# Adding the last graph's residual on TensorE, under the transposed maximum

**Profiler page.** The page is one execution under the profiler, slowest core; times in us unless marked ns, Lnnn a source line. Parts: engine busy times, 40 slices in busy tenths (PEclk is TensorE's granted clock), DMA queues, the critical chain, the costliest instruction groups (busy, mean ns, idle before and its releaser), DMA issues. The chain is left out here.

```text
span 216.1 us, 3947 instructions
## 1 busy us (share of the span) xinstructions
PE 204.6 (95%) x947; PEld 152.5 (71%) x947; DVE 192.8 (89%) x411; ACT 171.2 (79%) x464; POOL 177.6 (82%) x230
## 2 busy tenths in 40 slices
PE   6989999999999999999999999999999999999950
PEld 2667756777777777777778777777778777777740
DVE  1696979999999999999999999999989999999782
ACT  0958598888888898889898898889889898887511
POOL 4248789998999989898999989898998989896702
PEclk9999999999999999999999999999999999999997
DMA  5999999999997999999999989999999954101011
GB/s 159 238 322 294 323 288 280 270 292 200 263 186 223 181 229 243 192 194 166 277 159 311 206 190 228 217 247 190 230 169 248 211 121 100 49 0 49 5 49 49
DMA packets 60086, 42.39 MB, mean 196 GB/s; under 512 B 2786, under 2 KB 51810, under 8 KB 60064
## 3 DMA queue, kind: packets, MB, share of 16 engines
q1 hardware_dynamic: 42192, 32.35, 66.8%
q10 hardware_dynamic: 17728, 9.54, 23.7%
q0 software_dynamic: 144, 0.26, 0.5%
HBM read 37.94 MB, written 4.19 MB: 195 GB/s over the span
## 5 line engine op out<-in xcount | busy, mean ns | idle before, releaser
L666 POOL TENSOR_TENSOR a_lo<-a,a_hi 128x512 fp32r<-128x512 f32 x45 | 58.2, 1310 | 1.1 <-ACT a_hi L339 1.1
L347 ACT ACTIVATE at_hi<-at 128x512 fp32r<-128x512 f32 x60 | 37.3, 625 | 8.8 <-DVE at L478 8.7
L339 ACT ACTIVATE a_hi<-a 128x512 fp32r<-128x512 f32 x64 | 40.0, 627 | 1.8 <-issue 1.7
L478 DVE STREAM_TRANSPOSE at<-blocks 128x512 f32<-128x512 f32 x60 | 39.1, 691 | 0.0
L674 POOL TENSOR_TENSOR at_lo<-at,at_hi 128x512 fp32r<-128x512 f32 x30 | 38.3, 1299 | 0.0
L523 DVE TENSOR_TENSOR best<-rel_ps,best 128x512 f32<-128x512 f32 x47 | 32.2, 686 | 3.6 <-DVE best L523 0.5
L399 ACT ACTIVATE o<-t,shift,rstd 128x128 f32<-128x128 f32 x62 | 25.5, 483 | 5.1 <-POOL shift L773 5.1
L520 DVE SCALAR_TENSOR_TENSOR best<-rel_ps,c_col,best 128x512 f32<-128x512 f32 x32 | 24.0, 749 | 3.9 <-PE rel_ps L810 1.4
L808 PE MATMUL y_ps<-at_hi,x_hi 128*128 128x512 f32 x58 | 24.0, 414 | 0.1
L383 ACT ACTIVATE sum_rows<-z_ps,masks 128x128 fp32r<-128x128 f32 x64 | 20.4, 384 | 3.5 <-PE z_ps L804 2.6
L484 DVE TENSOR_TENSOR at_lo<-at,at_hi 128x512 fp32r<-128x512 f32 x28 | 23.1, 864 | 0.0
(11 more groups left out here) (139 smaller groups left out, 509.8 us busy)
## 6 DMA issues: line engine op xcount, KB each, us to landing
a<-in_adj_dram SPq DMA_DIRECT2D x29, 512.0 KB, 6.6
blocks<-in_adj_dram SPq DMA_DIRECT2D x30, 256.0 KB, 8.8
blocks<-in_adj_dram ACTq DMA_DIRECT2D x30, 256.0 KB, 9.7
xs<-in_x_dram SPq DMA_DIRECT2D x30, 128.0 KB, 9.3
out_dram<-o SPq DMA_DIRECT2D x30, 128.0 KB, 3.8
a<-in_adj_dram ACTq DMA_DIRECT2D x4, 128.0 KB, 5.5
a<-in_adj_dram SPq DMA_DIRECT2D x4, 128.0 KB, 4.8
a<-in_adj_dram ACTq DMA_DIRECT2D x1, 512.0 KB, 9.8
```

What stands on the lines that cost most here:

```text
L339: act.activation(a_hi[g % 2][:, j, :], a[g % 3][:, j, :], ACT.Copy, accum_out=sums[g % 2][:, j:j + 1]).then_inc(a_hi_done[j], 1)
L347: act.activation(at_hi[g % 2][:, k, :], at[g % 2][:, k, :], ACT.Copy, accum_out=sums[g % 2][:, C + k:C + k + 1]).then_inc(at_hi_done, 1)
L478: dve.transpose(at[g % 2][:, k, :], blocks[g % 3][:].rearrange("p i (h k e) -> p k i h e", k=C, e=2)[:, k]).then_inc(at_tr, 1)
L666: pool.tensor_tensor(a_lo[g % 2][:, SPLIT_Z.index(j), :], a[g % 3][:, j, :], a_hi[g % 2][:, j, :].bitcast(F32), ALU.subtract).then_inc(a_l ...
```

**Timings so far.**

| what | value |
| --- | --- |
| time, median of 3 runs | 218.72 us (218.28 to 218.97) |
| the profiled execution: its own time | 217.99 us |
| the profiled execution: span of the core | 216.1 us |
| TensorE (PE) busy | 204.6 us, 95% |
| VectorE (DVE) busy | 192.8 us, 89% |
| GpSimd (POOL) busy | 177.6 us, 82% |
| ScalarE (ACT) busy | 171.2 us, 79% |
| VectorE busy between 207.60 and 209.50 us | 1.75 us of 1.90 |
| TensorE busy between 207.60 and 209.50 us | 0.90 us of 1.90 |
| TensorE busy after 209.50 us | 0.00 us |

**Reference program.**

```python
def _layernorm(x, axis=-1, eps=1e-05):
    m = jnp.mean(x, axis=axis, keepdims=True)
    v = jnp.var(x, axis=axis, keepdims=True)
    return (x - m) / jnp.sqrt(v + eps)

A_fwd = [A1, A2, shifted]                       # A1 = A2 = adj
A_list = A_fwd + [jnp.swapaxes(a, 1, 2) for a in A_fwd]
A_list.append(eye)
A = jnp.stack(A_list, axis=0)
HW = (jnp.einsum('bnf,rfo->rbno', features, W[:, :F])
      + jnp.einsum('rd,rdo->ro', W_edges, W[:, F:])[:, None, None, :])
AHW = jnp.einsum('rbnm,rbmo->rbno', A, HW)
out = jnp.max(AHW, axis=0) + b

x = _layernorm(x + out, axis=-1)
```

**Modification.** In the last graph TensorE multiplies `xb` by the identity into the half's PSUM bank, and the transposes of the maximum are added onto it there. The two sums into `t` on VectorE are gone; the statistics, the normalization on ScalarE (first half) and that on VectorE (second half) read the PSUM bank. The other 15 graphs are as before.

```diff
@@ normalize (ScalarE)
                 for j in chunks:
-                    act.activation(o[g % 2][:, j, :], t[:, j, :], ACT.Identity, bias=shift[:, j:j + 1],
+                    summed = t[:, j, :] if g + 1 < GRAPHS else half_back(j // 2)[:, j % 2]
+                    act.activation(o[g % 2][:, j, :], summed, ACT.Identity, bias=shift[:, j:j + 1],
                                    scale=rstd[:, j:j + 1]).then_inc(o_done, 1)
@@ finish_half (VectorE)
                 dve.wait_ge(back_tr, g + 1 + h)
-                dve.wait_ge(xb_done, g + 1)
-                after(dve, o_done, C * g)
-                dve.tensor_tensor(t[:, chunks, :], half_back(h),
-                                  xb[g % 2][:, chunks, :], ALU.add).then_inc(t_done, 1)
-                dve.wait_ge(t_done, g + 1 + h)
                 dve.wait_ge(mean_done, C * g)
                 for j in range(2 * h, 2 * h + 2):
-                    dve.bn_stats(stats[:, j, :], t[:, j, :]).then_inc(stats_done, 1)
+                    dve.bn_stats(stats[:, j, :], half_back(h)[:, j % 2]).then_inc(stats_done, 1)
@@ the last normalization (VectorE)
             for j in LAST_ON_VECTOR:
-                dve.tensor_scalar(o[1][:, j, :], t[:, j, :], mean_var[:, j, 0:1], rstd[:, j:j + 1],
+                dve.tensor_scalar(o[1][:, j, :], half_back(j // 2)[:, j % 2], mean_var[:, j, 0:1], rstd[:, j:j + 1],
                                   ALU.subtract, ALU.mult).then_inc(o_last_done, 1)
@@ transpose_half_back (TensorE)
                 g = GRAPHS - 1
+
+                pe.wait_ge(t_done, g)
+                pe.wait_ge(xb_done, g + 1)
+                if h == 1:
+                    pe.wait_ge(max_done, maxima(g, len(X_RELS)))
+                pe.matmul(half_back(h), ident, xb[g % 2][:, 2 * h:2 * h + 2, :], start=True, stop=False)
                 pe.wait_ge(max_done, maxima(g, NR - len(Y_RELS) - 1 + len(Y_RELS) * (h + 1)))
-                pe.wait_ge(t_done, g)
                 for j in range(2 * h, 2 * h + 2):
-                    op = pe.transpose(half_back(h)[:, j - 2 * h], best_by_chunk[:, j * P:(j + 1) * P], ident)
+                    op = pe.matmul(half_back(h)[:, j - 2 * h], best_by_chunk[:, j * P:(j + 1) * P], ident,
+                                   is_transpose=True, start=False, stop=j % 2 == 1)
                 op.then_inc(back_tr, 1)
```

**Outcome.** New time over old: 0.9948, so faster.

| | before | after |
| --- | --- | --- |
| median time, 22 runs each | 218.79 us | 217.94 us |
| lowest time | 218.20 us | 217.19 us |
| ratio after to before, 95% interval | | 0.9948 (0.9924 to 0.9972) |

The kernel is faster by 0.52% with an interval of 0.28 to 0.76%; the medians are 0.85 us apart. (The ratio leaves out the longest, disturbed runs; the medians hold all.)

The account below looks back on a forecast made before the run. The prediction took VectorE's serial instructions in the last graph's tail as the bound, with GpSimd limiting a little. Its sum was 218.72 - 0.85 + 0.12 = 217.99 us, predicted as 218.0 us, range 217.4 to 218.7.

Parts of the forecast that it names:

- The forecast net gain: Last graph's tail: some 0.85 us of gain reach the end, less 0.12 us for reading PSUM.
- Each sum holds the chain: VectorE's tail, last graph: each removed residual sum delays the statistics behind it 0.44 us; without both, last variance 0.88 us earlier.
- GpSimd would take 0.03 us of it back: Last graph's tail: GpSimd's first-half work ends at 211.01 us, second power otherwise ready at 211.00; some 0.85 us reach the end.
- The plain f32 products: TensorE, last graph: one added product per half, estimated 0.51 us for 256 columns; neither should be waited for.
- Reading PSUM costs 0.12 us: Last graph's tail: four statistics and two normalizations reading PSUM may cost up to a few hundredths each, 0.12 us in all.
- The other side: Last graph: TensorE takes twice as long, second half arrives about 211.4 us, statistics 0.7 us later, 219.4 us; slower: chance 0.08.

**Why the prediction was right.**

The main cause of the gain is that two sums of 0.41 and 0.42 us no longer stand in VectorE's serial tail of the last graph. From the start of the last maximum to VectorE's normalization the kernel before took 4.20 us and the changed one 3.28, so 0.92 us less; reading PSUM took 0.05 us of that back, and to the end of the span 0.87 us were gained (7.67 to 6.80). The medians differ by 0.85 us (218.79 to 217.94), and the ratio, 0.9948 (0.9924 to 0.9972), allows 0.6 to 1.7 us. With the two sums put back on VectorE, their results read by nothing, and all else as after the change, that length was 4.22 us again and the time 218.80 us: that shows it.

The forecast net gain was 0.73 us (0.85 less 0.12). Three terms missed a little, all to the same side: 0.04 us in the sums, 0.03 us for GpSimd, 0.07 us for PSUM. That the forecast time of 217.99 us lies within 0.05 us of the measured 217.94 is in part luck: it started from 218.72 us, the median of 3 runs, and the 22 runs of the kernel before gave 218.79 us.

The steps, one by one:

- **Each sum holds the chain for its own start to the start of what follows, 0.44 us, both on the path.** Right. With the first half changed alone the normalization started 0.44 us earlier, with the second alone 0.47, with both 0.92. The forecast of 0.88 us was a little low, since the second sum also started later behind the variance than the statistics do now: from the start of the first variance to the second half's statistics it was 0.57 us before (210.16 to 210.73) and is 0.08 us now (212.00 to 212.08), so 0.49 us for this sum.
- **GpSimd would take 0.03 us of it back, since its work for the first half comes forward by one sum only.** Not seen: the second power moved by 0.92 us, all that VectorE won. The shift (the bias of the first half's normalization) started 0.15 us before the power, so GpSimd's records follow one another more closely than their lengths (0.19 us) say. GpSimd's idle time ahead of that power, 0.42 us before the change, is gone: the second half's sum just used it up. If VectorE finished the second half's variance still earlier, and the first half's not, the power could come forward by at most the 0.15 us to the start of the shift ahead of it; no run tried this.
- **The plain f32 products, estimated at 0.51 us each, fit beside the maxima.** Right. Their records span 0.60 us each; the transposes started 0.06 us after their maximum, before and after the change (208.05 to 208.11, 210.34 to 210.40). With the products left out, and so the last graph's residual, the tail was 3.28 us as with them and the time 217.89 us.
- **Reading PSUM costs 0.12 us over four statistics and two normalizations.** Too much, and spread over the wrong places; the figure was taken without a row behind it. The statistics cost the same (286 ns from SBUF, 282 and 288 ns from PSUM). VectorE's normalization carries it all, 342 to 406 ns for a chunk, 0.60 to 0.73 us for its two, so 0.13 us: near the forecast by luck. Of this only the first chunk's 0.06 us delay the end, since the second chunk's store is issued behind the first one's, 0.32 us after its chunk is ready. From the normalization's start to the span's end it was 3.47 us before and 3.52 us after, 0.05 us more.
- **The other side, TensorE at half its pace holding up the second half, 219.4 us.** It did not come: the second transposes were over 0.39 us before VectorE turned to them.

On the normalization the Trainium skill's page "VectorE: DVE Perf Modes" bears, in "Why PSUM operands drop a tier": a doubled f32 rate needs both SBUF read ports, and PSUM has one, so f32 from PSUM runs at the single rate. By the 0.96 GHz that the Trainium skill's page gives, 128 elements at the single instead of the doubled rate are an estimated 67 ns more; the trace agrees, with 64 ns. All runs have 128 elements, so none tells a lower rate from a fixed cost for each instruction: the cause of the 64 ns is not shown.

Two things were read well from the profile before: that VectorE at the end works through its instructions in series and the others wait for it, so that a first half's instruction is worth as much as a second half's, and that TensorE had room in just that stretch (0.90 us busy of the 1.90 from 207.60 to 209.50, nothing after).

**What to carry to other kernels.**

In a tail where one engine works through its instructions in series, an instruction taken off it is worth its start-to-start distance, also one for the part that ends first, as long as the next engine waits for it; here the trace's starts gave that within 0.05 us, and GpSimd's wait of 0.42 us was used up. An addition ahead of something that TensorE writes anyway can be put into the PSUM accumulation, if TensorE is idle there and the added operand is ready early. Then price the readers that now read PSUM one by one: some pay (VectorE's f32 normalization, 64 ns for 128 elements), some do not (its statistics), and what a reader pays counts only where it lies on the path to the end (here the first chunk, not the second).

**What the runs showed of the hardware.**

- VectorE's statistics of 128 f32 elements took 282 to 288 ns from PSUM and 286 ns from SBUF: no difference, where some had been expected.
- ScalarE's normalization of 128 f32 elements took 452 ns from PSUM and 484 ns from SBUF. It ends ahead of VectorE's (214.12 against 214.77 us after the change), so this gains nothing here.
- Two stores issued one behind the other on SyncE started 0.61 us apart (214.48 and 215.09 us), though the second one's data was ready at 214.77 us.
- One late load is larger than this whole change: TensorE waited 2.0 us for x in one profiled execution and 1.6 us in another of six, at a place that the change does not touch. Two profiles of one execution each would have given the wrong sign by their spans (216.1 us before, 217.6 us after).
